# A GRU with a mixture-of-experts layer: the tail of the tile work reordered, and x loaded at another step

## The diff under test

In the main steps from step 56 on, the load of x for the next unit is issued in the first step of a unit, after the gn matmuls, instead of in the seventh step of the unit before; its magnitude, its exponent and its scale move along by two or more steps. In the tail, tile 51 is taken up, gathered, turned and multiplied (`A`) before the last step ends, tiles 52 to 54 are taken up and tile 52 is gathered and turned ahead of the last group's rows; the hidden values of tile 50 are turned by TensorE (`HT`) and its down-projection follows one tile later; the last tiles' work is written out in an order of its own. `grow` hands out the list before it updates its running values.

```diff
+    def x_step(t):
+        return t % GS - (0 if t < FIRST + CYCLE else 2)
...
-        if t // GS + 1 < UNITS_X and t % GS < 2:
-            work += [("X1" if t % GS == 0 else "X2", t // GS + 1)]
+        if t // GS + 1 < UNITS_X and x_step(t) in (0, 1):
+            work += [("X1" if x_step(t) == 0 else "X2", t // GS + 1)]
...
+        if t == T - 1:
+            work += [("A", MAIN_TILES)]
...
     tail = [("R1", LAST)]
-    for j in range(MAIN_TILES, TILES + 2):
-        if j < TILES:
+    for j in range(MAIN_TILES, TILES):
+        if j > MAIN_TILES:
             tail += [("A", j)]
         if j + 1 < TILES:
             tail += [("E", j + 1)]
+        if j == MAIN_TILES + 1:
+            tail += [("D0", j - 2), ("D1", j - 2)]
+        tail += [("B", j)]
         if j == MAIN_TILES:
             tail += [("R2", LAST)]
-        if j < TILES:
-            tail += [("B", j)]
-        if MAIN_TILES < j <= TILES:
-            tail += [("HT", j - 1)]
-        if j == MAIN_TILES:
-            tail += [("D0", j - 1), ("D1", j - 1)]
-        elif j - 2 >= MAIN_TILES:
+        tail += [("HT", j - 1)]
+        if j > MAIN_TILES + 1:
             tail += [("D0", j - 2), ("D1", j - 2)]
+    tail += [("D0", TILES - 2), ("D1", TILES - 2), ("HT", TILES - 1), ("D0", TILES - 1), ("D1", TILES - 1)]
...
         def x_slot(j):
-            return 0 if j <= MAIN_TILES else 1 + (j - MAIN_TILES - 1) % 3
+            return 0 if j < MAIN_TILES else 1 + (j - MAIN_TILES) % 3
... (g_slot alike)
# SyncE
-                if t % GS == (4 if t < BS * EARLY else 6) and t // GS + 2 < UNITS_X:
+                if t % GS == 4 and t < BS * EARLY:
                     load_x(t // GS + 2)
+                elif t % GS == 0 and t >= FIRST + CYCLE and t // GS + 1 < UNITS_X:
+                    sp.wait_ge(gh_ready, behind_n(t))
+                    load_x(t // GS + 1)
...
-                for j in range(TILES):
+                for j in range(MAIN_TILES):
                     if t == base(j) - CYCLE:
-                        sp.wait_ge(gh_ready, behind_n(t))
-                        take_up(j)
-                        if j == MAIN_TILES:
-                            take_up(j + 1)
-                    elif j in (MAIN_TILES + 2, MAIN_TILES + 3) and t == T - 1:
                         sp.wait_ge(gh_ready, behind_n(t))
                         take_up(j)
                     elif t == base(j) - 2:
                         turn_gathered(j)
-                    elif t == base(j) + 3:
+                    elif t == base(j) + 3 and j < MAIN_TILES - 1:
                         turn_hidden(j)
+                if t == T - 6:
+                    take_up(MAIN_TILES)
+                    take_up(MAIN_TILES + 1)
+                elif t == T - 3:
+                    turn_gathered(MAIN_TILES)
+                elif t == T - 2:
+                    take_up(MAIN_TILES + 2)
+                    take_up(MAIN_TILES + 3)
+                elif t == T - 1:
+                    turn_gathered(MAIN_TILES + 1)
 
             turn_rows(LAST)
-            turn_gathered(MAIN_TILES + 1)
             turn_gathered(MAIN_TILES + 2)
# GpSimd, in grow
-                chain(G.tensor_tensor(tiles[:], tiles[:], scan[:, 3, 2 * E - 1:2 * E], ALU.add))
-                chain(G.tensor_tensor(tiles[:], tiles[:], scan[:, 0, 2 * E:2 * E + 1], ALU.add))
-                chain(G.tensor_tensor(next_v[:], next_v[:], grown, ALU.add))
                 G.tensor_copy(tile_list[:, g:g + 1], taken[:]).then_inc(list_ready, 1)
+                if g < GROUPS:
+                    (the same three)
...
-                for j in range(TILES):
-                    if t == base(j) - 3 or (j == MAIN_TILES + 1 and t == T - 2):
+                for j in reversed(range(TILES)):
+                    if t == (base(j) - 3 if j < MAIN_TILES else T - 4 + 2 * (j - MAIN_TILES)):
                         pool.wait_ge(gh_ready, behind_n(t))
                         gather(j)
# ScalarE
-                if t % GS == 6 and t // GS + 2 < UNITS_X:
+                if t % GS == 6 and t < BS * EARLY:
                     x_magnitude(t // GS + 2)
+                elif t % GS == 1 and t >= FIRST + CYCLE and t // GS + 1 < UNITS_X:
+                    x_magnitude(t // GS + 1)
...
                 if j == MAIN_TILES:
                     probabilities(LAST)
+                    take_hidden(j - 1)
                 magnitude(j)
                 if j > MAIN_TILES:
                     take_hidden(j - 1)
                 hidden_hi(j)
-                if j == MAIN_TILES:
-                    take_y(j - 1)
-                elif j >= MAIN_TILES + 2:
+                if j > MAIN_TILES:
                     take_y(j - 2)
```

More of the change, by code:

```diff
@@ L283, in x_slot @@
         def x_slot(j):
-            return 0 if j <= MAIN_TILES else 1 + (j - MAIN_TILES - 1) % 3
+            return 0 if j < MAIN_TILES else 1 + (j - MAIN_TILES) % 3
         def g_slot(j):
-            return 0 if j <= MAIN_TILES else 1 + (j - MAIN_TILES - 1) % 4
+            return 0 if j < MAIN_TILES else 1 + (j - MAIN_TILES) % 4
         def t_slot(j):
@@ L564, in turn_gathered @@
                 sp.wait_ge(x_gathered[j % 4], 16 * (j // 4 + 1))
-                if j and j <= MAIN_TILES:
+                if j and j < MAIN_TILES:
                     sp.wait_ge(b_mm, j)
-                elif j > MAIN_TILES + 3:
+                elif j >= MAIN_TILES + 3:
                     sp.wait_ge(b_mm, j - 2)
@@ L661, in gather @@
                 pool.wait_ge(h_stored, 16 * there)
-                if j - 4 > MAIN_TILES:
+                if j - 4 >= MAIN_TILES:
                     pool.wait_ge(gathered_turned[j % 4], 16 * (j // 4))
-                elif j > MAIN_TILES:
+                elif j >= MAIN_TILES:
                     pool.wait_ge(gi_mm, GI_BATCHES)
@@ L718, in grow @@
                 chain(G.tensor_tensor(taken[:], taken[:], fold[:, 0:1], ALU.add))
-                chain(G.tensor_tensor(tiles[:], tiles[:], scan[:, 3, 2 * E - 1:2 * E], ALU.add))
-                chain(G.tensor_tensor(tiles[:], tiles[:], scan[:, 0, 2 * E:2 * E + 1], ALU.add))
-                chain(G.tensor_tensor(next_v[:], next_v[:], grown, ALU.add))
                 G.tensor_copy(tile_list[:, g:g + 1], taken[:]).then_inc(list_ready, 1)
+                if g < GROUPS:
+                    chain(G.tensor_tensor(tiles[:], tiles[:], scan[:, 3, 2 * E - 1:2 * E], ALU.add))
+                    chain(G.tensor_tensor(tiles[:], tiles[:], scan[:, 0, 2 * E:2 * E + 1], ALU.add))
+                    chain(G.tensor_tensor(next_v[:], next_v[:], grown, ALU.add))
             chain(G.memset(square[:, 0], 0.0))
@@ L891, in hidden_hi @@
                 act.wait_ge(ffn_ops, ffn(j, "UP_SCALE"))
-                if j and j <= MAIN_TILES:
+                if j and j < MAIN_TILES:
                     act.wait_ge(hid_turned[(j - 1) % 2], 16 * ((j - 1) // 2 + 1))
+                elif j == MAIN_TILES:
+                    act.wait_ge(tail_turned, 1)
                 elif j == MAIN_TILES + 1:
@@ L896, in hidden_hi @@
                 elif j:
-                    act.wait_ge(tail_turned, j - 1 - MAIN_TILES)
+                    act.wait_ge(tail_turned, j - MAIN_TILES)
                 S.activation(hid16s[h_slot(j)][:, 0, 0:HE], hid[:], ACT.Copy, scale=hscale[:, 0:1]
@@ L901, in take_hidden @@
             def take_hidden(j):
-                act.wait_ge(tail_turned, j - MAIN_TILES + 1)
+                act.wait_ge(tail_turned, j - MAIN_TILES + 2)
                 if j >= MAIN_TILES + 2:
                     act.wait_ge(d_mm, j - 1)
+                elif j >= MAIN_TILES:
+                    act.wait_ge(pads_made, 1)
                 else:
-                    act.wait_ge(pads_made, 1)
+                    act.wait_ge(d_mm, j)
                 S.copy(hidTs[t_slot(j)].rearrange("p c t -> p (c t)"), turned_ps[:, 0:2 * HB * P]
@@ L1160, in behind_r @@
                 if t // GS + 1 < UNITS_X:
-                    if t % GS == 0:
+                    if x_step(t) == 0:
                         x_measure(t // GS + 1)
-                    elif t % GS == 1:
+                    elif x_step(t) == 1:
                         x_largest(t // GS + 1)
-                    elif t % GS == 2:
+                    elif x_step(t) == 2:
                         x_scale(t // GS + 1)
@@ L1424, in project @@
                 elif n > 1 and not bank and (i + 1) // 2 < UNITS_X:
-                    pe.wait_ge(x_scaled, (i + 1) // 2 + 1)
+                    early = BS * (i - 1) < FIRST + CYCLE
+                    pe.wait_ge(x_scaled, ((i + 1) // 2 if early else i // 2) + 1)
                 at = i % 2 * BTOK
@@ L1471, in down @@
                 if todo[0] == DOWN[0]:
-                    if j < MAIN_TILES:
+                    if j < MAIN_TILES - 1:
                         pe.wait_ge(hid_turned[j % 2], 16 * (j // 2 + 1))
                     else:
-                        pe.wait_ge(tail_taken, j - MAIN_TILES + 1)
+                        pe.wait_ge(tail_taken, j - MAIN_TILES + 2)
```

(4 more changed lines are left out.)

## The program it belongs to

```python
def cell(h, x):                      # 256 steps, h is 16 x 512
    i_r, i_z, i_n = jnp.split(x @ W_ih + b_ih, 3, axis=-1)
    h_r, h_z, h_n = jnp.split(h @ W_hh + b_hh, 3, axis=-1)
    r, z = sigmoid(i_r + h_r), sigmoid(i_z + h_z)
    n = tanh(i_n + r * h_n)
    return (1 - z) * n + z * h

scores = einsum('btd,ed->bte', h, Wg)          # E = 8
topk_s, topk_i = top_k(scores, 2)
probs = softmax(topk_s)                        # w: probs spread over the 8 experts
for e in range(8):                             # hidden width 352
    u = silu(h @ W1[e].T) * (h @ W2[e].T)
    y = y + w[..., e:e+1] * (u @ W3[e].T)
out = x + y
```

## Baseline

| what | value |
|---|---|
| median of three runs | 1493.3 us (1492.27 to 1495.22) |
| profiled execution, time / span | 1495.69 us / 1494.0 us |
| mean granted TensorE clock | 0.961 |
| TensorE busy (matmuls) | 1365.8 us, 91% |
| VectorE / ScalarE / GpSimd busy | 69% / 51% / 27% |
| chain that ended last | TensorE 74%, VectorE 10%, DMA 7%, issue 6% |

### Profiler output for the unedited kernel

One profiled execution on the slowest core, in us unless ns is written; L12 is line 12 of the kernel. 1 busy time (PEld: TensorE's weight loads), 2 busy tenths in 40 slices (PEclk: granted clock), 3 DMA queues, 4 the chain that ended last, 5 costly groups with the idle time before them and its releaser, 6 DMA issues.

```text
span 1494.0 us, 86343 instructions
## 1 busy us (share of the span) xinstructions
PE 1365.8 (91%) x36674; PEld 1175.3 (79%) x36674; DVE 1037.7 (69%) x4117; ACT 765.5 (51%) x2165; POOL 407.6 (27%) x850
## 2 busy tenths in 40 slices
PE   2887778799999999999999999999999999988995
PEld 1877777788888888888888888888888888874653
DVE  7787788767777677677677676777777777763441
ACT  6666576545454454445445444454544545443542
POOL 1000112123222322223332222222323332335443
PEclk9988788799999999999999999999999999998998
DMA  8445524334444444435435455444555533346752
GB/s 287 129 138 130 106 84 105 57 55 71 67 74 75 78 64 71 69 75 78 67 74 70 64 75 76 66 71 74 75 73 79 71 71 70 59 72 106 116 90 30
DMA packets 248569, 125.53 MB, mean 84 GB/s; under 512 B 190975, under 2 KB 223743, under 8 KB 248192
## 3 DMA queue, kind: packets, MB, share of 16 engines
q1 hardware_dynamic: 230240, 86.37, 32.8%
q0 software_dynamic: 17952, 33.64, 12.5%
HBM read 59.12 MB, written 35.72 MB: 63 GB/s over the span
## 4 chain that ended last, share of the span: by engine, by line
PE 74%; DVE 10%; DMA 7%; issue 6%; POOL 1%; ACT 1%; SPq 1%; another core or an unknown queue 0%; DVEq 0%; POOLq 0%; ACTq 0%
PE gn_bank L1411 13%; PE gz_ps L1411 12%; PE b_ps L1433 9%; PE gi_ps L1433 8%; PE gr_ps L1402 6%; PE y_ps L1480 6%; PE gr_ps L1396 6%; PE b_ps L1464 6%; PE a_ps L1464 6%; DMA out_y<-wih,mt 4%; DMA out_y<-work,mt 2%; DVE wexp L1076 2%; DVE npre L1106 1%; DVE nmh L1112 1%; DVE znh L1118 1%
## 5 line engine op out<-in xcount | busy, mean ns | idle before, releaser
L1411 PE MATMUL gn_bank<-hlog,whh 128*128 128x32 f16 x8192 | 252.7, 177 | 16.2 <-issue 15.8
L1411 PE MATMUL gz_ps<-hlog,whh 128*128 128x32 f16 x8192 | 246.6, 177 | 10.7 <-issue 10.5
L1411 PEld LDWEIGHTS gn_bank<-hlog,whh 128*128 128x128 f16 x8192 | 227.6, 96 | 20.8 <-issue 19.6
L1411 PEld LDWEIGHTS gz_ps<-hlog,whh 128*128 128x128 f16 x8192 | 224.9, 96 | 11.3 <-issue 11.3
L681 POOL DMA_INDIRECT out_y<-work,mt x57 | 93.6, 1642 | 494.7 <-PE gz_ps L1411 442.5
L865 ACT ACTIVATE rs<-rpre,sc 128x64 f32<-128x64 f32 x256 | 88.6, 346 | 213.1 <-DVE rpre L1093 211.7
L1396 PEld LDWEIGHTS gr_ps<-hlog,whh 128*128 128x128 f16 x4096 | 130.7, 96 | 58.1 <-DVE hlog L1121 34.5
L1433 PE MATMUL b_ps<-xs,wih 128*128 128x64 f16 x4752 | 163.8, 198 | 6.0 <-issue 5.1
L1396 PE MATMUL gr_ps<-hlog,whh 128*128 128x16 f16 x4096 | 141.2, 170 | 30.4 <-DVE hlog L1121 29.6
L1433 PEld LDWEIGHTS b_ps<-xs,wih 128*128 128x128 f16 x4752 | 154.5, 101 | 7.9 <-issue 6.6
L1433 PE MATMUL gi_ps<-xs,wih 128*128 128x64 f16 x4464 | 151.9, 197 | 5.4 <-issue 5.2
(11 more groups left out here) (214 smaller groups left out, 2282.3 us busy)
## 6 DMA issues: line engine op xcount, KB each, us to landing
wexp<-in_w_units SPq DMA_DIRECT2D x46, 256.0 KB, 3.8
x_raw<-in_x_feat SPq DMA_DIRECT2D x32, 256.0 KB, 3.5
out_y<-in_x_tok SPq DMA_DIRECT2D x16, 512.0 KB
h_tok<-xrow SPq DMA_DIRECT2D x32, 256.0 KB
wexp<-in_w_hh SPq DMA_DIRECT2D x4, 768.0 KB, 6.6
wexp<-in_w_inproj SPq DMA_DIRECT2D x4, 768.0 KB, 11.9
wexp<-in_w_units SPq DMA_DIRECT2D x15, 192.0 KB, 4.6
mt<-meta SPq DMA_DIRECT2D x71, 1.0 KB
```

Of the source, the lines that this page charges most:

```text
L1411: mm = pe.matmul(dst[:, j], whh[:, i, k, m * P:(m + 1) * P], h[:, k], start=False, stop=True, skip_group_check=True)
```

## A guess before measuring

The prediction took TensorE, busy nearly without a break, to bound the main steps and one chain of waits and adds the tail: 1493.3 - 7 (tail) - 2.5 (main steps) = 1483.8 us, range 1478 to 1488.5.

## On the chip

New time over old: 1.0229, so slower.

The changed kernel took 1529.8 us (median of 10 runs, 1521.8 to 1540.64) against 1494.26 us before (10 runs); the ratio is 1.0229, 95% interval 1.0193 to 1.0264. The forecast was 1483.8 us.

The account below looks back on a forecast made before the run.

Parts of the forecast that it names:

- The gain in the main steps: Main steps: x's load leaves the seventh step, so TensorE pauses less there; 2.5 us of gain, an estimate.
- the gn matmuls' 13.3 us of pauses: Recurrence: TensorE's unexplained pauses, about half put in the seventh step, where x's load meets a gathered tile's turning.
- The row turning: Third step: with the gathered tile's turning, lengthens pauses by 0.5 us in 25 units; about 1505 us; slower 0.02.
- The tail: After the main steps: one chain bounds it; gather 55 and every add behind it come about 7 us sooner.
- the positions of the last group: Tail, VectorE: ready at about 1346.7 instead of 1349.34, as the wait for the first up-projection goes.
- the store of metadata: Tail, GpSimd: the last group's store, at 1353.44 before, moves 6.7 us forward once two waits go.
- The pace of the adds: Tail: adds into the output follow each other at about 5.9 us a tile, and this should stay.

## Review

### Why the prediction was wrong

- **The main cause.** x's 256 KB load was put in front of a tile's 1 KB of metadata on the same queue of SyncE, in the first step of a unit (eight steps of the recurrence). GpSimd's gather waits for that metadata, so the gather and the store of metadata behind it slid from the second step, where they ran under the long matmuls of an up- and a down-projection, into the third step. TensorE pauses there, mostly for 0.3 to 0.5 us at a time, during these two indirect DMAs and just behind them, and after such pauses, in 12 of 23 third steps, its granted clock fell from 1.00 to 0.50 for about 3 us. The third steps of 23 units lost 47.5 us: 19.0 us are added pauses (4.4 to 23.4 us), 14.3 us the projection of x at the lower clock (its time over the 2.26 us of a calm step, pauses taken out, went from 2.1 to 16.4 us), and the rest, 14.2 us, is the difference. About 7 us of it stay when the order is mended; the change also put a small matmul of x's exponent into the third step, and in the units of that run whose gather starts within 4 us of the second step's start the third step takes 5.90 us against 5.70 us in such units before, which makes 4.6 us in 23 units, an estimate. With the metadata issued ahead of x and nothing else altered the kernel took 1499.16 us instead of 1529.8 us, a ratio of 1.0016 (0.9986 to 1.0046) to the kernel before; with the gather of the second step and the store behind it held back in the kernel before, and x left where it was, it took 1536.75 us (ratio 1.0261, 1.0201 to 1.0321).
- **The gain in the main steps** was put at 2.5 us, for the load of x leaving the seventh step. This is the step that failed: the 23 units lost 45.2 us. The forecast took it that only pauses of TensorE could be won there; I asked what the load would no longer collide with, and not what would queue behind it at its new place. The seventh steps did become shorter, by 10.4 us, and their pauses fell from 9.0 to 3.6 us. The forecast put about half of the gn matmuls' 13.3 us of pauses there (it was 8.4 us) and laid them to x's load meeting the turning of a gathered tile, but they too stand beside GpSimd's gather and store: 12.5 of 15.1 us of all pauses in the kernel before lie within an indirect DMA's row or the 0.9 us behind it, which together cover 273 of 938 us, and with the load gone the sixth step's gather starts 4.0 us after its step's start in the median instead of 4.5 us. The first two steps gained 10.8 us, but two small matmuls of x's exponent went from them to the third and fourth. With the metadata issued first and the rest of x's move kept, the fourth and fifth steps lose 19.4 us and the third 9.5 us. Of this the trace shows 4.2 us as TensorE's wait for VectorE's work on x's exponent; the cause of the rest is not shown. The move is then worth nothing measurable.
- **The row turning** (a DMA that turns the finished rows) was named as what could turn the forecast round, with a tile's turning beside it, at 0.5 us in 25 units. Its slide into the third step did happen, and costs nothing measurable: with it alone moved there the kernel took 1494.15 us (ratio 1.0007), and with it put back in the changed kernel, x's move kept, the kernel still took 1529.87 us. The danger was seen in the right step, from the wrong DMA and at a quarter of its size.
- **The tail** was to give 7 us through a sooner start of the adds. Measured from the start of the recurrence's last step, the adds began at 35.8 us instead of 40.6 us, 4.8 us sooner. The term that fell short is the positions of the last group: forecast 2.6 us sooner, they came 0.8 us sooner (9.8 instead of 10.6 us), since the ranks' matmuls now stand behind the second up-projection in TensorE's order (8.8 instead of 8.4 us). The forecast also let the store of metadata follow the positions at once, and it began 1.0 us behind them. The pace of the adds was to stay: here the 19 intervals took 115.1 us instead of 110.3 us, so that even this head start was gone at the end, but in the other traces they took 109.6 to 112.7 us with the changed tail and 108.6 to 113.3 us with the old one, so this much is scatter. From the start of the last step to the end the tail took 151.9 us on average in four traces with the change and 155.3 us in four without it, about half of the forecast gain. With the tail's changes alone the kernel took 1497.07 us, ratio 1.002 (0.999 to 1.0049), so that no gain shows in its time.

Here is the sooner start, in the changed kernel: VectorE's positions, then two pieces of the chain of waits (start, length, what), and the first tail add on GpSimd.

```profile
1385.31 0.17 DVE L1245 TENSOR_TENSOR rank<-gi_ps,base_e 128x8 f32<-128x8 f32 x1 [0.69 <-PE gi_ps L1535]
...
1385.99 0.17 DVE L1257 CAST pos_i<-pos 128x2 int32<-128x2 f32 x1
```

```profile
1386.99 1.03 POOL meta L704
...
1401.96 3.59 DMA wih<-h_tok,mt
```

```profile
1411.98 1.62 POOL L693 DMA_INDIRECT out_y<-wih,mt  x1 [0.31 <-issue]
```

The last step began at 1376.23 us here and at 1338.79 us before, so the last of VectorE's rows, the positions, is 0.8 us sooner, the store of metadata 3.9 us (10.8 instead of 14.7 us), the gather 4.9 us (25.7 instead of 30.6 us) and the add 4.8 us.

### What to carry to other kernels

Before a large load is moved, look at what the same queue issues next and who waits for it: with a 1 KB transfer behind 256 KB, the gather that waits for it started 5.5 us after its step's start in the median, against 3.8 us with the two swapped and 2.6 us before. Follow that chain to the engine's neighbours, since an engine off the critical path (GpSimd, busy 26% of the time) can slow TensorE by when it works. And price a pause of TensorE with the clock behind it: 19.0 us of pauses came with 14.3 us more in the next group of matmuls alone.

### What the runs showed of the hardware

- TensorE paused for "issue" (a wait for nothing that the profile shows) beside GpSimd's gather and the store of metadata behind it, mostly 0.3 to 0.5 us at a time, when they ran under the recurrence or the projection of x. Inside the up- and down-projections, with outputs of 128x352 and 128x512, stood one of the 70 such pauses in units 8 to 30 of the changed kernel. Pauses go on after GpSimd's rows have ended: in the changed kernel with the row turning put back, the gather's row ended at 1182.05, the store's at 1183.38, and pauses lasted from 1181.94 to 1183.83, while their queue moved 0.26 MB from about 1182.8 to 1184.5. The Trainium skill, page "Perfetto Trace Analysis", section "DMA Instruction — SWDGE (GPSIMD)", says that such a row ends with the last descriptor and not with the moving of the data; the trace agrees, as the gather's row had ended 0.7 us before the first of its data moved. What in this pair of DMAs makes the pauses, the descriptors or the data, is open: no run here took them apart. That TensorE's own instructions came late is the less likely cause by the changed kernel's trace: there 34 of 40 groups of pauses end 1.3 to 1.8 us behind the start of a store's row, and they start anywhere from 2.8 us before to 3.0 us behind the nearest packet of the instruction queue.
- The granted clock fell after three pauses of 1.24 us in all, in a stretch in which TensorE was otherwise at work, and not after every such group: 12 of 23 times in the changed kernel. The Trainium skill, page "TensorE: Matmul & The Clock Gate", section "A second HAM failure mode: psum-queue depth-cycling", tells of a kernel whose short idle moments between groups of matmuls made the clock swing between its two levels; the trace agrees as far as the two levels go, 1.00 and 0.50, though here the pauses stood inside a group of matmuls and not between groups.
